# The last tile of a DLRM tower in two halves: products sent, regrouped and fed to the layers 128 columns at a time

### What does this kernel compute?

```python
e = stack([tbl_f[ids[:, f]] for f in range(26)], axis=1)      # 2048 x 26 x 128
x = r_dense_features                                          # 2048 x 128
sd = einsum('bfd,bd->bf', e, x)
ss = einsum('bfd,bgd->bfg', e, e)
pairs = ss[:, iu, ju]                                         # the 325 pairs f < g
h = concatenate([x, sd, pairs, x], axis=1)                    # 2048 x 607
h = maximum(h @ W_top1 + b_top1, 0)                           # 512
h = maximum(h @ W_top2 + b_top2, 0)                           # 256
y = h @ W_top3                                                # 2048 x 1
```

### Which lines change?

In the last tile, the products are stored and read back in two halves with semaphores of their own, and the three layers run first for half 0, then for half 1, on 128 columns each. Half 0 is sent when batches 0 and 1 are out; SyncE issues its nine reads. Half 1 is sent after batch 3; SyncE issues six of its reads and ScalarE three. The transposes of half 1 move behind batch 1 as one group, and both second-layer steps of the tile before move behind batch 3. The layers of the last tile put their intermediates into `vectors` rather than `work`. The total of layer matmuls of the last tile goes from 72 on 256 columns to 144 on 128 columns, plus two for layer 3. Cut to its core:

```diff
+LAST_BY_SP = [0, 2, 3, 5, 6, 8]
+LAST_BY_ACT = [1, 4, 7]
...
+        def half_out(queue, u):
+            queue.wait_ge(act_grams, 2 * (tiles - 1) + u + 1)
+            queue.wait_ge(dve_grams, 2 * (tiles - 1) + u + 1)
+            queue.dma_start(half_grams_out[u], half_grams[:, u].rearrange("p j q -> p (j q)")).then_inc(half_sent[u], 16)
+
+        def half_back(queue, u, some):
+            queue.wait_ge(half_sent[u], 16)
...
+            back = half_grams_out[u].rearrange("(c i) (n x) -> n i c x", c=CGROUPS, n=len(ROWS))
+            for n in some:
+                r = ROWS[n]
+                queue.dma_start(half_pairs[FIRST[n]:FIRST[n] + r, u].rearrange("p c k q -> p c (k q)"),
+                                back[n, 0:r]).then_inc(half_regrouped[u], 16)
...
-            t = tiles - 1
-            regroup_out(sp, t)
-            regroup_back(sp, t, range(0, len(ROWS), 2))
-            store(t - 1)
-            store(t)
+            half_out(sp, 0)
+            half_back(sp, 0, range(len(ROWS)))
+            half_out(sp, 1)
+            half_back(sp, 1, LAST_BY_SP)
+            store(tiles - 2)
...
+            def half_layer1(u, m):
+                c = slice(m * P, m * P + P)
+                to, done = half_free(u, m)
+                if (u, m) == (0, 0):
+                    pe.wait_ge(x_split, tiles)
+                with_high(to, wd_hi[:, c], wd_lo[:, c], half(x_hi[:], u), first=True)
+                nc.tensor.matmul(to, wd_hi[:, c], half(x_lo[:], u), start=False, stop=False)
+                if m == 0:
+                    pe.wait_ge(pairs_hi_out, tiles + u)
+                for k in range(KC):
+                    with_high(to, w1_hi[:, k, c], w1_lo[:, k, c], half(pairs_hi[:, k, :], u))
+                if m == 0:
+                    pe.wait_ge(pairs_split, tiles + u)
+                for k in range(KC):
+                    last = nc.tensor.matmul(to, w1_hi[:, k, c], half(pairs_lo[:, k, :], u), start=False, stop=k == KC - 1)
+                last.then_inc(done, 1)
...
@@ tensor engine, the loop over tiles
                 multiply(t, 1, 0)
+                if t == tiles - 1:
+                    break
                 turn(t, 1, range(0, GB // 2))
...
-            layer3(tiles - 2)
-            for m in range(M1):
-                layer1(tiles - 1, m)
+
+            t = tiles - 1
+            multiply(t, 1, 1)
+            turn(t, 1, range(GB))
+            multiply(t, 2, 0)
+            layer1(t - 1, 3)
+            multiply(t, 2, 1)
+            multiply(t, 3, 0)
+            multiply(t, 3, 1)
             for m in range(M2):
-                layer2(tiles - 1, m)
-            layer3(tiles - 1)
+                layer2(t - 1, m)
+            half_layer1(0, 0)
+            layer3(t - 1)
+            for m in range(1, M1):
+                half_layer1(0, m)
+            for m in range(M2):
+                half_layer2(0, m)
+            half_layer1(1, 0)
+            half_layer3(0)
+            for m in range(1, M1):
+                half_layer1(1, m)
+            for m in range(M2):
+                half_layer2(1, m)
+            half_layer3(1)
...
@@ scalar engine, behind the loop over tiles
             t = tiles - 1
+            gram_out(t, 2)
+            round_x(t)
+            half_round_pairs(0)
+            layer_out(t - 1, M1)
+            layer_out(t - 1, M1 + 1)
+            half_back(act, 1, LAST_BY_ACT)
+            half_layer_out(0, 0)
             layer_out(t - 1, M1 + M2)
-            round_x(t)
-            regroup_back(act, t, range(1, len(ROWS), 2))
-            round_pairs(t)
-            for step in range(STEPS):
-                layer_out(t, step)
+            for step in range(1, M1):
+                half_layer_out(0, step)
+            half_round_pairs(1)
+            for m in range(M2):
+                half_layer_out(0, M1 + m)
+            half_layer_out(1, 0)
+            half_layer_out(0, M1 + M2)
+            for step in range(1, STEPS):
+                half_layer_out(1, step)
...
@@ vector engine, behind the loop over tiles
             t = tiles - 1
+            gram_out(t, 1)
+            block_out(t, turned_block(1, 1))
+            block_out(t, turned_block(1, 3))
+            split_r1(t - 1, M1 - 1)
+            gram_out(t, 3)
             split_x(t)
-            split_pairs(t)
-            for m in range(M1):
-                split_r1(t, m)
+            half_split_pairs(0)
             for m in range(M2):
-                weigh(t, m)
-
+                weigh(t - 1, m)
+            for u in range(SUBS):
+                if u == 1:
+                    half_split_pairs(u)
+                for m in range(M1):
+                    half_split_r1(u, m)
+                for m in range(M2):
+                    half_weigh(u, m)
```

More of the change, by code:

```diff
@@ L178, in build_dlrm_tower @@
         y = r2[0:1, 0, :]
+        half_grams = work[:, at[0]:at[1]].rearrange("p (u j q) -> p u j q", u=SUBS, j=VECTORS)
+        half_pairs = work[:, at[1]:at[2]].rearrange("p (u c k q) -> p u c k q", u=SUBS, c=CGROUPS, k=KC)
         staged = [staging[:, 0:STAGE], staging[:, STAGE:2 * STAGE], work[:, at[1]:at[1] + STAGE]]
@@ L186, in build_dlrm_tower @@
         grams_out = nc.dram_tensor("grams_out", (tiles, len(ROWS), P, KC * RUN), F32, kind="Internal").ap()
+        last_r1 = vectors[:, 0:2 * TILE].rearrange("p (m s) -> p m s", m=2)
+        last_r2 = vectors[:, 2 * TILE:(2 + M2) * TILE].rearrange("p (m s) -> p m s", m=M2)
+        last_y = vectors[0:1, (2 + M2) * TILE:(3 + M2) * TILE]
+        half_grams_out = nc.dram_tensor("half_grams_out", (SUBS, P, VECTORS * HALF), F32, kind="Internal").ap()
         ps_v = [psum(f"ps_v{b}", [P, 512]) for b in range(V_BANKS)]
@@ L225, in build_dlrm_tower @@
         regrouped = sem("regrouped")
+        half_sent = [sem(f"half_sent{u}") for u in range(SUBS)]
+        half_regrouped = [sem(f"half_regrouped{u}") for u in range(SUBS)]
         pairs_hi_out = sem("pairs_hi_out")
@@ L255, in regroup_back, with half, half_step, in_half @@
                                 back[n, 0:r]).then_inc(regrouped, 16)
+        def half_out(queue, u):
[4 more added lines that the diff above has]
+            queue.wait_ge(half_sent[u], 16)
+            if u == 0:
+                queue.wait_ge(pairs_hi_out, tiles - 1)
+                queue.wait_ge(pairs_split, tiles - 1)
+            back = half_grams_out[u].rearrange("(c i) (n x) -> n i c x", c=CGROUPS, n=len(ROWS))
[3 more added lines that the diff above has]
+                                back[n, 0:r]).then_inc(half_regrouped[u], 16)
+        def half(a, u):
+            return a.rearrange("p (c u q) -> p c u q", c=CGROUPS, u=SUBS)[:, :, u, :]
+        def half_step(u, step):
+            return step_number(tiles - 1, u * STEPS + step)
+        def in_half(bank):
+            return ps_h[bank][:, 0:TILE // 2].rearrange("p (c q) -> p c q", c=CGROUPS)
         block = ctx.enter_context(nc.Block())
@@ L315, in _ @@
                     load_x(t + 1)
-            t = tiles - 1
-            regroup_out(sp, t)
-            regroup_back(sp, t, range(0, len(ROWS), 2))
-            store(t - 1)
-            store(t)
+            half_out(sp, 0)
[4 more added lines that the diff above has]
+            for u in range(SUBS):
+                number = half_step(u, STEPS - 1)
+                sp.wait_ge(layer_read[number % 2], number // 2 + 1)
+            sp.dma_start(out[(tiles - 1) * TILE:, :].rearrange("b o -> o b"), last_y).then_inc(stored, 16)
             sp.wait_ge(stored, 16 * tiles)
@@ L468, in layer3, with half_free, half_layer2, half_layer3 @@
                 nc.tensor.matmul(to[0:1], ones[:], r2[:, M2 - 1, :], start=True, stop=True).then_inc(done, 1)
+            def half_free(u, step):
+                number = half_step(u, step)
+                pe.wait_ge(layer_read[number % 2], number // 2)
+                return in_half(number % 2), layer[number % 2]
+            def half_layer1(u, m):
[14 more added lines that the diff above has]
+                last.then_inc(done, 1)
+            def half_layer2(u, m):
+                c = slice(m * P, m * P + P)
+                to, done = half_free(u, M1 + m)
+                for k in range(M1):
+                    if m == 0:
+                        made = half_step(u, k)
+                        pe.wait_ge(layer_read[made % 2], made // 2 + 1)
+                    with_high(to, w2_hi[:, k, c], w2_lo[:, k, c], half(r1_hi[:, k, :], u), first=k == 0)
+                    if m == 0:
+                        pe.wait_ge(r1_split, (tiles - 1 + u) * M1 + k + 1)
+                    last = nc.tensor.matmul(to, w2_hi[:, k, c], half(r1_lo[:, k, :], u), start=False, stop=k == M1 - 1)
+                last.then_inc(done, 1)
+            def half_layer3(u):
+                to, done = half_free(u, M1 + M2)
+                pe.wait_ge(r2_weighted, (tiles + u) * M2)
+                nc.tensor.matmul(to[0:1], ones[:], half(last_r2[:, M2 - 1, :], u), start=True, stop=True).then_inc(done, 1)
```

(57 more changed lines are left out.)

### What did one profiled run look like?

How to read it: one execution, slowest core, us unless ns; L and a number is a source line. 1 busy time by engine, 2 the same in 40 slices (tenths; PEclk the granted TensorE clock), 3 DMA queues, 4 the chain that set the end, 5 groups by cost and what they waited for, 6 DMA issues and landing times.

```text
span 392.6 us, 14031 instructions
## 1 busy us (share of the span) xinstructions
PE 351.7 (90%) x6264; PEld 315.9 (80%) x6264; DVE 218.7 (56%) x458; ACT 137.9 (35%) x254; POOL 275.5 (70%) x260
## 2 busy tenths in 40 slices
PE   0799795799699999999999999999999999999546
PEld 0688594698589998899989998999889897999445
DVE  4699644474257643784468555764388345853112
ACT  3464404044122443243433342244334333234213
POOL 5898877877777777777777777777777777771000
PEclk9999788599899999999999999999999999999959
DMA  5965423422143222612252224322251224320210
GB/s 176 276 186 184 115 65 95 133 63 57 50 143 91 62 58 58 179 48 65 56 154 74 63 58 141 92 67 57 53 182 48 63 58 141 88 53 25 93 40 0
DMA packets 31951, 36.41 MB, mean 93 GB/s; under 512 B 7228, under 2 KB 27412, under 8 KB 31892
## 3 DMA queue, kind: packets, MB, share of 16 engines
q0 software_dynamic: 8192, 16.79, 16.4%
q1 hardware_dynamic: 21511, 18.03, 14.8%
q10 hardware_dynamic: 2189, 0.70, 0.7%
HBM read 28.42 MB, written 7.09 MB: 90 GB/s over the span
## 4 chain that ended last, share of the span: by engine, by line
PE 70%; POOL 20%; issue 6%; DMA 3%; ACT 0%; ACTq 0%; DVE 0%; POOLq 0%; SPq 0%
POOL rows L337 20%; PE ps_v L380 16%; PE ps_v L382 14%; PE ps_g L413 11%; PE ps_h L428 8%; PE ps_v L396 6%; PE ps_h L429 6%; PE ps_i L356 3%; PE ps_h L445 3%; PE ps_h L461 2%; DMA grams_out<-work 1%; PE ps_h L468 1%; PE ps_h L437 1%; DMA work<-grams_out 1%; DMA rows<-in_tbl,idx 1%
## 5 line engine op out<-in xcount | busy, mean ns | idle before, releaser
L337 POOL DMA_INDIRECT rows<-in_tbl,idx x256 | 275.2, 1075 | 80.3 <-issue 76.5
L380 PE MATMUL ps_v<-onehot,table_hi 128*128 128x256 f32 x608 | 151.9, 290 | 0.8 <-DVE onehot L731 0.8
L382 PE MATMUL ps_v<-onehot,table_lo 128*128 128x256 f32 x608 | 147.8, 284 | 0.0
L731 DVE TENSOR_SCALAR onehot<-staging,rown_sb 128x512 fp32r<-128x512 f32 x280 | 126.8, 505 | 31.8 <-PE ps_v L382 27.0
L380 PEld LDWEIGHTS ps_v<-onehot,table_hi 128*128 128x128 f32 x608 | 117.3, 193 | 8.7 <-issue 7.9
L382 PEld LDWEIGHTS ps_v<-onehot,table_lo 128*128 128x128 f32 x608 | 117.4, 193 | 0.0
L567 ACT COPY vectors<-ps_v 128x512 f32<-128x512 f32 x70 | 43.7, 638 | 128.6 <-PE ps_v L382 107.7
L413 PE MATMUL ps_g<-vectors 128*32 128x27 f32 x4096 | 56.6, 198 | 7.6 <-issue 6.1
L413 PEld LDWEIGHTS ps_g<-vectors 128*32 128x32 f32 x4096 | 47.5, 113 | 18.8 <-issue 10.0
L775 DVE TENSOR_TENSOR r_lo<-work,r_hi 128x256 fp32r<-128x256 f32 x32 | 13.6, 426 | 66.6 <-ACT r_hi L596 66.6
L396 PE MATMUL ps_v<-eye_sb,rows 128*128 128x128 f32 x256 | 39.4, 288 | 9.2 <-DMA rows<-in_tbl,idx 9.0
(11 more groups left out here) (54 smaller groups left out, 323.0 us busy)
## 6 DMA issues: line engine op xcount, KB each, us to landing
grams_out<-work SPq DMA_DIRECT2D x8, 864.0 KB, 4.5
rows<-in_tbl,idx POOLq DMA_INDIRECT x256
staging<-in_small_tables SPq DMA_DIRECT2D x14, 256.0 KB, 3.3
work<-in_small_tables SPq DMA_DIRECT2D x6, 256.0 KB, 4.2
x<-in_dense SPq DMA_DIRECT2D x6, 128.0 KB, 2.3
work<-grams_out SPq DMA_DIRECT2D x8, 78.0 KB
staging<-in_w SPq DMA_DIRECT2D x2, 256.0 KB, 3.8
work<-in_w_dense SPq DMA_DIRECT2D x2, 256.0 KB, 3.2
```

The costliest lines, as they stand in the source:

```text
L337: nc.gpsimd.indirect_dma_start(rows[u][:, v, :], None, tables[f], bass.IndirectOffsetOnAxis(ap=idx[:, t, u, f:f + 1], axis=0),).then_inc(r ...
L380: nc.tensor.matmul(to, table_hi[:, l, chunk, :], a, start=chunk == 0 and h == 0, stop=False, skip_group_check=True)
L382: last = nc.tensor.matmul(to, table_lo[:, l, chunk, :], a, start=False, stop=chunk == CHUNKS - 1, skip_group_check=True)
L731: last = nc.vector.tensor_scalar(onehot[:, unit % RING, c, :, :], spread[min(t, 1)], rown_sb[:, chunk:chunk + 1], None, ALU.is_equal)
```

### What were the times without the change?

| what | value |
|---|---|
| time, median of 3 runs | 392.01 us (391.68 to 394.29) |
| the profiled execution: its time, its span | 394.46 us, 392.6 us |
| its mean granted TensorE clock | 0.956 |
| TensorE matmul busy | 351.7 us (90%) |
| GpSimd busy | 275.5 us (70%) |
| VectorE busy | 218.7 us (56%) |
| ScalarE busy | 137.9 us (35%) |

### What was predicted before the run?

The last tile's chain of products, store, reads back and layers sets the end. From 368.5 us, 144 x 0.12 = 17 us, layer 3 and small waits reach 386.6; a 3.1 us tail gives span 389.7. Predicted time 389.0 us, range 382 to 397.

### What happened to the run time?

Before, four runs beside it gave a median of 393.15 us (391.68 to 394.47). The changed kernel took 405.76 us (median of four, 398.23 to 412.1). The prediction was 389.0 us (range 382 to 397), faster; the kernel became slower, by 0.9 to 2.3% even on that count.

What follows compares the result with a forecast made beforehand.

Steps and rivals of the forecast that it cites:

- the idle stretch and the low clock should go: Last tile, TensorE idle 372 to 378 us at clock 0.50, then 0.64: both vanish, saving about 10 us of wait.
- The time of a half matmul: Last tile's layers: each 128-column matmul counted at 0.12 us, limited by its weight load; 144 take 17 us.
- The strongest way to the other side: Last tile's layers: 128-column matmuls cost 0.21 us each, 144 add 13 us, about 402 us; slower by over 1%: chance 0.27.
- four passes: Reason given for 0.21 us per 128-column matmul, as layer 3's matmul suggests.
- The row that it leaned on: Layer 3's entry in the earlier profile, read as one matmul: 0.60 us for 256 plain columns.
- The start of half 0: Last tile: products end near 366 us, TensorE runs the previous tile's layer 2 until about 368.5, then half 0.
- The waits between layers: Last tile after 368.5 us: only "small waits", counted together with layer 3, up to 386.6 us.
- The gain from sending early: Last tile's products: half 0 sent near 358.7 us, back near 367; half 1 travels meanwhile, back near 374.

Runs made afterwards that it cites:

- the change, second trace: The changed kernel run once more, unaltered, for a trace: median 402.86 us (393.81 to 404.0); the traced execution took 402.85 us, span 401.0 us.
- the change, first trace: The changed kernel as first measured (median 405.76 us); the traced execution was a longer one, 410.88 us with a span of 409.1 us.

### Why was the prediction wrong?

The main cause of the outcome is the running of the last tile's layers on 128 columns. It doubles their matmuls and makes each hardly shorter (0.112 us on 128 columns, 0.118 us on 256, at full clock), and in all four traces with these layers TensorE's clock was at half speed for half of them or more. With this part alone on the kernel before, the time went from 392.71 to 415.13 us, a ratio of 1.0526 (1.0454 to 1.0598); with all of the change except this part, so with the layers left at 256 columns, it was 0.991 (0.9863 to 0.9956) of before.

**The step that failed: "the idle stretch and the low clock should go".** The prediction took the low clock for a matter of TensorE standing idle for the regrouped products, and counted 144 matmuls at 0.12 us as 17 us. The idle stretch did go. The clock fell all the same: in the traced execution it went from 1.00 to 0.50 at about 376.2 us, 0.4 us behind a wait of 0.46 us, and stayed there to the end though TensorE was recorded as busy for 12.27 of the next 12.30 us, so that the layers of both halves took 32.5 us (373.25 to 405.7 us). The same 144 matmuls, each given 256 columns to stream, ran at 1.00 from 376 us on, with waits in the same places. And with 128-column layers alone put into the kernel before, the clock was still at 0.50 after 32 us of them, where the 256-column layers had it back within 4 us. Of the 19.4 us between the forecast span, 389.7 us, and the traced one, 409.1 us, 14.4 us lie in these layers (32.5 us against 18.1 us) and 4.7 us in their later start. In the Trainium skill, "TensorE: Matmul & The Clock Gate", section "What's actually happening", the throttle is the default state and activity releases it. The trace of the changed kernel does not bear that out where activity is read as recorded busy time: TensorE was busy for 10.00 us of 10.00 us from 395 us on, at 0.50.

**The time of a half matmul, 0.12 us whatever its columns: right, at full clock.** A 128-column matmul took 0.112 us at a granted clock of 1.00, against 0.118 us for 256 columns before (1.42 us for twelve). That already halves nearly all that TensorE gets done in a microsecond. The prediction had it from eight transposes, another kind of matmul; that the weight load is what limits it was argued and not tested. The Trainium skill, on the same page under "LDWEIGHTS (loading the stationary operand)", puts a load of 128 columns at 128 / 1.2 = 107 ns. In the trace the loads start 0.11 us apart at the clock 1.00 (each record is 0.19 us long), which agrees with it, and 0.21 us apart at 0.50, twice the page's figure.

**The strongest way to the other side, 402 us: the right price for the wrong reason.** The prediction named 0.21 us for a half matmul, from four passes. The 0.213 us came, but from the clock: at 1.00 the same instruction took 0.112 us, so there are no four passes. The row that it leaned on, 0.60 us, holds two matmul records of layer 3, not one. That its 402 us lies near the measured 405.76 us is luck.

**The start of half 0, forecast at 368.5 us: 4.7 us early.** In the trace it started at 373.25 us. With the second layer taken out, 185 small products follow one another with one break of 0.49 us, and then TensorE pauses for 2.4 us while the trace shows nothing that it waits for; with the second layer back between them the pause was gone. So the products ended at 367.26 us rather than near 366 us. Behind the pause the clock was at 0.50, and the 24 second-layer matmuls took 5.4 us, where 2.5 us lay between the two forecast times. Then came 0.5 us of waiting for ScalarE.

**The waits between layers, hardly counted.** The forecast had 18.1 us from the start of half 0 to the end of layer 3, nearly all of it 144 x 0.12 us. With each half matmul given 256 columns and the clock at 1.00, the layers of the two halves took 20.6 us: about 3 us are waits for ScalarE where a step or a half changes. So the clock alone is not the whole miss.

**The gain from sending early: right in kind.** A half is stored in some 3 us instead of 3.96 us, half 0's products were back by 364.4 us where 367 us was forecast, half 1 travels while TensorE is busy, and with the layers left at 256 columns these parts alone brought 0.9%.

By medians on one chip: 393.6 us before; 389.5 us with the sends and the order of the change and the layers whole, on 256 columns; 399.4 us with the 144 matmuls each on 256 columns; 402.9 us for the change. These medians also hold what the executions differ by ahead of the last tile. A cleaner measure is the stretch from the store of the products of the tile before the last, which no edit touches, to the end of the span:

| the kernel traced | from that store to the end | mean granted clock there |
|---|---|---|
| before | 326.97 to 392.6 us, 65.6 us | 0.92 |
| sends and order of the change, layers whole on 256 columns | 323.72 to 386.9 us, 63.2 us | 0.94 |
| the change, each half matmul on 256 columns | 328.13 to 398.6 us, 70.5 us | 0.98 |
| the change, second trace | 325.36 to 401.0 us, 75.6 us | 0.87 |
| the change, first trace | 325.98 to 409.1 us, 83.1 us | 0.76 |
| the change, the second layer of the tile before back between the products | 330.56 to 413.4 us, 82.8 us | 0.77 |
| before, with the layers on 128 columns alone | 327.59 to 414.4 us, 86.8 us | 0.76 |

So the doubled number of matmuls, with its waits, costs some 7 us (70.5 against 63.2 us), and the clock 5 and 13 us more in the two traces of the change. These are single traces. The shorter executions of the change, 393.81 to 400.64 us, are no slower than the four with each half matmul on 256 columns, 395.42 to 400.59 us; the price of the clock is one that some executions pay in full and some in small part.

What stays open is why and when the clock falls within the 128-column matmuls. In one trace it fell after 3 us of them, in another after 12 us, both times within half a microsecond of a wait for ScalarE of about that length; but such waits lie earlier in the second trace too, and in the one with 256 columns, without a fall. An execution of 393.81 us seems to have escaped it. That fits the spread of the change's time, 393.81 to 412.1 us, against 390.86 to 397.71 us for all executions of the kernel before, though part of both lies ahead of the last tile.

### What carries over to other kernels?

Cutting the columns of a matmul in half buys an earlier start only if the matmul gets shorter with them: look in the trace for its time per instruction, and if it is set by something else, a split doubles the work. When a stretch on TensorE is to be priced, price it at both clocks, and do not take a busy engine for one at full clock: read the granted clock of that stretch. When executions vary ahead of the change, measure from a point that the change does not touch. A transfer can be split without splitting the computation behind it; here the first was the gain and the second the loss.

### What did the runs show of the hardware that was not expected?

- With 128-column fp32r matmuls the granted clock fell from 1.00 to 0.50 at the end of a wait of 0.54 us in one trace and 0.4 us behind a wait of 0.46 us in another. It then stayed at 0.50 though TensorE was recorded as busy for 12.27 of 12.30 us (376.2 to 388.5 us), and in the kernel before with 128-column layers it did not rise in 32 us of them. The same matmuls with 256 columns held 1.00 with waits in the same places.
- An fp32r matmul with weights of its own took 0.112 us on 128 columns and 0.118 us on 256 at the clock 1.00, and 0.213 us on either at 0.50.
- After 185 matmuls of 27 columns, with one break of about 0.5 us among them, TensorE paused for 2.39 to 2.41 us in all four traces (three kernels) with that order, with nothing to wait for in the trace. In the kernel before, and with layers set between the products, its pauses there are 0.4 to 0.5 us. What it is was not tested. In all four traces one packet of 0.02 MB of the queue of instructions moved some 0.2 us before the pause; in the three traces without the pause such a packet moved among layer matmuls.
